# Unread and repeated products on TensorE in the attention of a conv, attention and expert kernel

**Profiler page.** The page is one execution under the profiler, slowest core; times in us unless marked ns, Lnnn a source line. Parts: engine busy times, 40 slices in busy tenths (PEclk is TensorE's granted clock), DMA queues, the critical chain, the costliest instruction groups (busy, mean ns, idle before and its releaser), DMA issues. The chain is left out here.

```text
span 3485.8 us, 67315 instructions
## 1 busy us (share of the span) xinstructions
PE 2983.5 (86%) x20880; PEld 2387.1 (68%) x20880; DVE 2138.3 (61%) x7608; ACT 1671.6 (48%) x3061; POOL 677.1 (19%) x632
## 2 busy tenths in 40 slices
PE   7994888989888888888888988889856899967999
PEld 3443667767676676776767767677644788856888
DVE  4663777565776766667666576666752677653443
ACT  2663654444545545355453544545522666522443
POOL 4882020220202202112021120210210100032000
PEclk9997999888899998899888899889967899988999
DMA  5984443232433333324233233332312655334443
GB/s 157 284 256 146 110 108 96 85 90 70 103 93 92 89 86 83 103 82 99 77 81 101 84 89 86 83 102 66 92 56 68 215 172 175 116 108 96 166 142 109
DMA packets 275251, 393.57 MB, mean 113 GB/s; under 512 B 42961, under 2 KB 205921, under 8 KB 270945
## 3 DMA queue, kind: packets, MB, share of 16 engines
q1 hardware_dynamic: 264544, 367.15, 36.4%
q0 software_dynamic: 10496, 24.13, 2.9%
HBM read 149.75 MB, written 105.05 MB: 73 GB/s over the span
## 5 line engine op out<-in xcount | busy, mean ns | idle before, releaser
L1253 DVE CUSTOM_DVE_ANT_0 a_gain<-a_ps_sc,a_gain 128x256 f32<-128x256 f32 x2048 | 769.5, 421 | 341.9 <-ACT a_gain L1043 223.8
L1543 PE MATMUL a_ps_sc<-a_k_st,a_q_st 128*128 128x256 f32 x4096 | 815.0, 333 | 142.0 <-DVE a_mx L1253 113.4
L1043 ACT ACTIVATE a_gain<-a_ps_sc 128x512 f32<-128x512 f32 x1024 | 595.4, 599 | 508.8 <-PE a_ps_sc L1543 406.4
L1543 PEld LDWEIGHTS a_ps_sc<-a_k_st,a_q_st 128*128 128x128 f32 x4096 | 625.3, 211 | 287.5 <-DVE a_mx L1253 184.1
L913 POOL DMA_INDIRECT a_xr<-xn_tok,a_pick_row x80 | 77.7, 972 | 1699.3 <-DVE a_pick_row L1296 1605.2
L426 PE MATMUL f_ps_conv<-f_pad,f_w_all 32*32 32x512 f32 x4608 | 212.8, 630 | 10.9 <-DMA f_bias_t<-conv_b 9.1
L1610 PEld LDWEIGHTS a_ps_w<-a_probT,a_v_tok 128*128 128x128 f32 x1536 | 209.5, 219 | 15.6 <-issue 15.0
L1610 PE MATMUL a_ps_w<-a_probT,a_v_tok 128*128 128x128 f32 (+1 forms) x1536 | 215.9, 304 | 0.5 <-ACT a_probT L1074 0.5
L1588 PE MATMUL a_ps_w<-a_kT,a_q_bd 128*128 128x512 f32 (+1 forms) x384 | 195.1, 640 | 10.3 <-DVE a_q_bd L1306 7.1
L931 POOL TENSOR_SCALAR a_hot<-a_iota,a_pick_f 128x256 fp32r<-128x256 f32 (+1 forms) x160 | 180.7, 1144 | 1.4
L1253 DVE DVE_READ_ACCUMULATOR2_ANT a_mx<- 128x1 f32 x2048 | 169.1, 83 | 0.0
(11 more groups left out here) (275 smaller groups left out, 6563.1 us busy)
## 6 DMA issues: line engine op xcount, KB each, us to landing
a_q_st<-a_q_hi SPq DMA_DIRECT2D x256, 128.0 KB
a_q_st<-a_q_lo SPq DMA_DIRECT2D x256, 128.0 KB
f_xin<-x SPq DMA_DIRECT2D x32, 512.0 KB, 8.3
f_xres<-x SPq DMA_DIRECT2D x64, 256.0 KB, 4.7
t_tok<-f_t_sb SPq DMA_DIRECT2D x16, 1024.0 KB, 7.8
xn_tok<-f_xn_sb SPq DMA_DIRECT2D x16, 1024.0 KB, 4.5
a_xn<-xn_tok SPq DMA_DIRECT2D x16, 1024.0 KB, 6.0
a_k_st<-a_ks_hi SPq DMA_DIRECT2D x512, 32.0 KB
```

The source lines that it names most:

```text
L1043: act.activation(gain[:, u % 2].rearrange("p a s -> p (a s)"), ps_sc[:, u % 2, 1, :], ACT.Relu).then_inc(s_gain, 1)
L1253: ins = dve.tensor_tensor_reduce(gain[:, u % 2, j, :], ps_sc[:, u % 2, 0, HALF * j:HALF * j + HALF], gain[:, u % 2, j, :], 1.0, NEG, ALU.a ...
L1543: ins = pe.matmul(ps_sc[:, u % 2, part, HALF * j:HALF * j + HALF], q_st[:, s, P * i:P * i + P], k_st[:, s, j, HALF * part:HALF * part + HA ...
```

**Timings so far.**

- time before, median of 3: 3504.11 us (3483.82 to 3508.71)
- profiled execution, its own time: 3487.57 us
- its span: 3485.8 us
- mean granted clock: 0.908
- PE busy (share of the span): 2983.5 us (86%), 20880 instructions
- DVE busy: 2138.3 us (61%)
- ACT busy: 1671.6 us (48%)
- POOL busy: 677.1 us (19%)

**Task.**

```
x = x + grouped_conv3x3(group_norm(x))                       # x: 16 x 256 x 32 x 32, 8 groups
t = tokens(x)                                                # 16 batches x 1024 tokens x 256
t = t + attention(layer_norm(t))
t = t + experts_and_shared_ffn(layer_norm(t))

attention: Q, K, V = x @ W + b, 16 heads of 16
    K_sample = K[:, :, sample_idx]                           # 512 sampled keys
    s = Q @ K_sample.T / 4
    M = s.max(-1) - s.mean(-1)                               # per head and token
    top = top_k(M, 34)                                         # 34 rows of each head
    context = softmax(Q[top] @ K.T / 4) @ V                  # only for the chosen rows
    out = broadcast(V.mean), with out[top] = context         # then out @ Wo + bo
```

**Modification.**

`idle_products` issues products of the identity with itself, 512 columns wide in float32, into a PSUM bank whose content is then not read. They stand before the last of four value projections (4), before (3) and after (2) the spreading of the list, around the projection of the first chunk's rows (1 and 1), and around the turn of the second chunk's rows (1 and 1). The first of these places gets two waits. A flag, `again`, makes units issue the first of the two products of each part twice; it is set behind the list, in the first and the last chunk up to the turned probabilities, and in the units after the spread. The 64 units of a round have 31 in such places.

```diff
+def idle_products(pe, bank, square, count):
+
+    for _ in range(count):
+        pe.matmul(bank.rearrange("p (a t) -> p a t", a=4), square[:, :], square[:, None, :].broadcast_to([P, 4, P]),
+                  start=True, stop=True)
...
             def values(f):
                 for a in range(4):
+                    if later(f) and a == 3:
+                        pe.wait_ge(m_ok, f)
+                        pe.wait_ge(mean_ok, 2 * f + 2)
+                        idle_products(pe, ps_sc[:, 0, 0, :], ident, 4)
                     s, bank = f_begin(pe, f, ("V", a))
...
+            again = [False]
+
             def units(f, first, count):
...
-                        for j in range(2):
+                        for j in (0, 0, 1) if again[0] else (0, 1):
                             ins = pe.matmul(ps_sc[:, u % 2, part, HALF * j:HALF * j + HALF], q_st[:, s, P * i:P * i + P],
                                             k_st[:, s, j, HALF * part:HALF * part + HALF], start=True, stop=True)
...
                     pe.wait_ge(s_gain, UNITS * (k + 1) + some.done())
+                if left > 1:
+                    idle_products(pe, ps_sc[:, 1, 1, :], ident, 3)
                 spread_list(k)
+                if left > 1:
+                    assert some.done() <= 1
+                    idle_products(pe, ps_sc[:, 1, 0, :], ident, 2)
 
                 pe.wait_ge(own_ok, k + 1)
+                again[0] = True
                 some()
...
                 turn_rows(k, 0)
+                idle_products(pe, ps_w[:, 3, :], ident, 1)
                 project_rows(k, 0)
+                idle_products(pe, ps_w[:, 3, :], ident, 1)
                 for c in range(NC):
+                    again[0] = c in (0, NC - 1)
                     row_scores(k, c)
...
+                    if c == 0:
+                        idle_products(pe, ps_w[:, 1, :], ident, 1)
                     if c < NC - 1:
                         turn_rows(k, c + 1)
+                    if c == 0:
+                        idle_products(pe, ps_w[:, 1, :], ident, 1)
                     some()
                     if c < NC - 1:
                         project_rows(k, c + 1)
                     some()
+                    again[0] = False
                     turn_probs(k, c)
...
                     spread(k, a)
+                again[0] = True
                 some()
                 if left > 2:
 
@@
                 some()
                 some()
+                again[0] = False
```

**Outcome.** Run time went down by 0.99%.

| | before | after |
|---|---|---|
| time, median of 10 | 3495.62 us (3481.73 to 3508.71) | 3466.61 us (3460.95 to 3472.73) |
| ratio, 95% interval | | 0.9901 [0.9876, 0.9926] |
| profiled execution, span | 3487.57 us, 3485.8 us | 3472.73 us, 3471.0 us |
| mean granted clock | 0.908 | 0.958 |
| PE busy, instructions | 2983.5 us, 20880 | 3080.1 us, 22208 |

A forecast was written before the change was run, and what follows sets the result against it. TensorE was taken as busiest in a round of about 144 us, though some pieces wait for VectorE and gathered rows. Net 3.8 us per round, about 55 over 15 rounds, less a third, gave 3466 us, between 3400 and 3520.

The forecast's parts named there:

- The prediction's step that named this: Last chunk: TensorE is busy nearly all the time, so a clock fall costs about 8 us, in about half the rounds.
- the queries once more: Queries behind the last units: 1 us per round given back, counted beside the 8 us of the last chunk.
- what the prediction expected back elsewhere: First row scores, last values and turned tokens: some 2.5 us per round back, partly hidden by VectorE; queries 1 us.
- The cost: Of 19 us added work per round, 4 us on the path, before the first row scores and among first chunk's steps.
- The return: Per round: 4.3 us on average from last-chunk falls, 1 us at the queries, some 2.5 us at the other places.
- net 3.8 us per round: Whole round: given back less 4 us cost; over 15 rounds about 55 us, a third taken off for falls that stay.
- The way to a slower kernel that the prediction named: VectorE hides the gain, falls persist, added work costs 3 us net per round: about 3550 us; slower by over 1%: 0.18.
- One more term: Units in 31 of 64 places: 62 repeats per round, each half of 0.27 us, 8 us together, mostly falling into pauses.

**Why the forecast held, and which of its terms did not.**

The main cause of the gain is the repeated products in the last of a round's five chunks, and of these the ones at its three short pauses and right behind them. With the repeats in the last chunk alone the kernel took 3438.44 us against 3497.41 us before (0.9814 [0.978, 0.9849]); with the whole change except them it took 3507.88 us (1.0022 [0.9996, 1.0049]). With only the four units at and right behind the pauses repeated it took 3430.69 us (0.9832 [0.9756, 0.9907]), with only the two units ahead of the pauses 3511.83 us (1.0064 [1.0025, 1.0103]). Before, TensorE's granted clock fell from 2.4 to 1.2 GHz in the last chunk of about half of the rounds and stayed low for 17 us, over context products that it executes without a pause; such a last chunk took 26.8 us and not 20.4. With the whole change none took over 22.2 us: the clock still fell at this place in seven of fifteen rounds, but was back after some 3 us. Why the repeats shorten the fall is not shown; the sum of the three pauses is 1.55 us before and 1.47 us after. The Trainium skill, in "TensorE: Matmul & The Clock Gate", section "A second HAM failure mode: psum-queue depth-cycling", describes a kernel in which short idle times between groups of matmuls, while PSUM banks are cycled, let the clock swing between its two levels. By that rule short pauses suffice; this trace agrees, with three pauses of 0.38 to 0.59 us ahead of the fall.

The prediction's step that named this was right: the fall in the last chunk costs time at once because TensorE is busy nearly all the time there, 8 us in about half of the rounds. Measured are 6.4 us in the last chunk (26.8 less 20.4) and most of the rest at the queries behind it; the middle rounds took 139 to 141 us or 146 to 150 us. The forecast counted the queries once more, as 1 us of their own.

The step that missed is what the prediction expected back elsewhere: 2.5 us per round at the first row scores, the last values and the turned tokens, and 1 us at the queries. The stretch with the last values grew by 0.5 us and the one behind the list by 1.3 us; only the first chunk got shorter, by 0.7 us. The granted clock did rise there (from 0.75 to 0.93 behind the list), but before, VectorE had set the pace there: all pauses of 0.3 us and more in it end with VectorE. With the unread products alone the rounds without a fall in the last chunk took 139.9 to 140.5 us (before 139.4 to 140.5), and the kernel took 3509.03 us (1.0080 [1.0035, 1.0125]; its median is 11.6 us above that of the kernel before). The queries needed no repeats of their own: they took 5.6 us in every round with repeats in the last chunk alone, because before they had been slow only in rounds whose last chunk had fallen, 6.8 to 7.1 us. (With only four units repeated, two rounds had queries of 7.1 us although their last chunk had not fallen, so this is not wholly secure.) The repeats behind the scatter only cost, 0.4 to 0.5 us per round (11.1 us where it is 10.6 without them).

The cost was forecast as 4 us per round on the path, and about that came out: 2.6 us in the four stretches that grew, 0.6 us in the last chunk (21.0 us where an undisturbed one took 20.4), and in the first chunk 12.3 us where the repeats without the unread products left 11.6. So the cost was sized rightly. The return was not far off in sum: net 3.8 us per round less a third is 2.5, and 1.9 us were measured (29 us over 15 rounds). But it comes mostly from one place where the forecast had several, so its closeness is in part luck. That the time came out within 1 us of the forecast (3466.61 and 3466 us) is luck too: the forecast took 38 us off 3504.11 us, and in ten executions the kernel before had a median of 3495.62 us, from which 29 us went. Most of what the change spent again is the unread products: with the repeats alone, at all their places, the kernel took 3446.51 us (0.9842 [0.981, 0.9874]), 20 us less than with the whole change, although in most rounds it had a stop of 1.8 to 2.7 us that the others lack. Because of that stop, what the repeats outside the last chunk are worth is not settled; without unread products the first chunk took 11.6 us with its repeats and 13.2 without.

The way to a slower kernel that the prediction named, that the falls persist and the added work comes out on the path, is what happens without the repeats in the last chunk: 3507.88 us, though not the 3550 us that were named.

One more term was too low. A repeated product was costed at about 0.13 us, which is right at full clock (starts 0.12 us apart). In the kernel after a short fall comes some 40 us into nine of fifteen rounds, within a run of unit products, and there they start 0.21 us apart: a unit of six then needs 1.28 us, against some 0.89 us per unit of four before, at VectorE's pace. That is part of where the stretch behind the list grew: 39 unit products in one piece of 7.00 us. With such a fall the stretch took 19.7 to 19.9 us, without 18.8, and 18.3 before; with the unread products and no repeats there it took 18.8 too, so the first half microsecond is theirs. The Trainium skill, in "TensorE: Matmul & The Clock Gate", section "Back-to-back issue gap", gives the isolated gap between products of N columns as N / 2.4 + 2.5 ns at full clock and N / 1.2 ns at half. For 256 columns that makes, as an estimate, 109 and 213 ns; the trace's 0.12 and 0.21 us agree.

**What to carry to other kernels.**

Look for the place where TensorE pauses shortly and then has long work of its own: there a fall of the clock comes out in the time at once (6.4 us of a last chunk), and a few products put at and right behind the pauses paid, while the same put ahead of them did not. Where another engine's chain sets the pace, a full clock is worth little: here it brought back what the unread products cost in an undisturbed round, no more. Time a change of many parts once by its parts: here one sixth of the added products (12 of 75 per round), alone, gave more than the whole change, 3438.44 us where the kernel before took 3497.41.

**What the hardware showed that was not expected.**

- TensorE's clock fell to half although no pause near it was above 0.59 us, and stayed there for 17.1 us while TensorE was busy nearly throughout (11.85 of 12 us in one window). Whether it fell in a given round differed between rounds whose instructions were the same and whose pauses ahead of the fall were the same to 0.01 us; what decides this is not settled here.
- With the repeats the clock fell at the same place in seven of fifteen rounds, and was back after some 3 us. A fall then cost 1.1 us and not 6.4.
- The number of such rounds most likely scatters the time of a kernel, at some 8 us each. Nineteen executions of the kernel before lay between 3447.01 and 3520.23 us, the fastest at a granted clock of 0.923 and the slowest at 0.900; ten of the kernel after between 3460.95 and 3472.73 us. A profiled execution can thus be untypical: that of the unread products alone took 3482.9 us at a median of 3509.03 us.
- With all unread products taken out and all repeats kept, TensorE stopped for 1.81 to 2.70 us within a run of eight transposes that have no wait between them. No other kernel here did.
